# Copying a quarter of the score-maxima tiles out of PSUM with ScalarE and joining the copies on VectorE

**Profiler page.** The page is one execution under the profiler, slowest core; times in us unless marked ns, Lnnn a source line. Parts: engine busy times, 40 slices in busy tenths (PEclk is TensorE's granted clock), DMA queues, the critical chain, the costliest instruction groups (busy, mean ns, idle before and its releaser), DMA issues. The chain is left out here.

```text
span 5136.4 us, 137310 instructions
## 1 busy us (share of the span) xinstructions
PE 4503.9 (88%) x58178; PEld 1935.1 (38%) x58178; DVE 4043.2 (79%) x7628; ACT 2486.7 (48%) x2723; POOL 2074.9 (40%) x2375
## 2 busy tenths in 40 slices
PE   0005999999999999999999999999999998998998
PEld 0001344444433333333333444444444443554444
DVE  9997877777788888888887778777777761886666
ACT  0000455555555555555555555555555565662221
POOL 3205666666641111111116666666666665221000
PEclk9997899999999999999999999999999998998999
DMA  9911000000012222222220000000000002000000
GB/s 385 422 42 51 20 17 17 17 17 17 20 43 71 73 76 75 73 74 71 73 68 21 17 17 18 21 12 15 17 10 9 9 6 92 2 3 9 19 19 21
DMA packets 156221, 264.05 MB, mean 51 GB/s; under 512 B 77177, under 2 KB 103681, under 8 KB 142849
## 3 DMA queue, kind: packets, MB, share of 16 engines
q1 hardware_dynamic: 70912, 118.52, 6.9%
q0 software_dynamic: 74224, 69.66, 5.4%
q10 hardware_dynamic: 10512, 67.44, 3.2%
HBM read 144.87 MB, written 85.26 MB: 45 GB/s over the span
## 5 line engine op out<-in xcount | busy, mean ns | idle before, releaser
L374 DVE TENSOR_REDUCE mx<-M 128x1 f32<-128x512 f32 x4096 | 2701.7, 687 | 623.2 <-PE M L87 597.6
L245 ACT ACTIVATE probs<-S 128x1024 f32<-128x1024 f32 x2048 | 2098.0, 1024 | 1649.7 <-PE S L87 1637.6
L87 PE MATMUL M<-k_stack,q_stack 96*32 96x512 f16 x16384 | 1745.9, 387 | 47.5 <-DVE mx L374 26.2
L87 PE MATMUL S<-q_stack,k_stack 97*32 97x512 f16 x16384 | 1309.3, 379 | 8.5 <-PEq L1729 7.3
L1064 POOL DMA_INDIRECT gval<-in_edge_values,gidx x1024 | 972.9, 950 | 342.8 <-issue 342.8
L305 PE MATMUL O<-probs,v 128*32 128x512 f32 x8192 | 1089.5, 593 | 0.6 <-ACT o_sums L233 0.3
L316 PE MATMUL O<-probs,ones 128*32 128x512 f32 x8192 | 1089.3, 592 | 0.0
L87 PEld LDWEIGHTS M<-k_stack,q_stack 96*32 96x32 f16 x16384 | 507.2, 94 | 1014.6 <-DVE mx L374 585.5
L87 PEld LDWEIGHTS S<-q_stack,k_stack 97*32 97x32 f16 x16384 | 513.0, 97 | 819.7 <-issue 570.4
L839 POOL DMA_INDIRECT slot_table<-ev,idx x640 | 623.7, 975 | 240.5 <-issue 240.5
L635 PE MATMUL M<-mv,gmat 128*128 128x8 f32 x2 | 0.6, 357 | 406.6 <-DVE mv L612 406.6
(11 more groups left out here) (194 smaller groups left out, 2987.2 us busy)
## 6 DMA issues: line engine op xcount, KB each, us to landing
slot_table<-edge_zero ACTq DMA_DIRECT2D x64, 1024.0 KB, 19.8
edge_rc<-in_edges SPq DMA_DIRECT2D x32, 1024.0 KB, 10.2
list<-slot_table POOLq DMA_DIRECT2D x128, 256.0 KB, 3.3
slots<-slot_table POOLq DMA_DIRECT2D x128, 256.0 KB, 3.3
gval<-in_edge_values,gidx POOLq DMA_INDIRECT x1024
x_norm<-in_x SPq DMA_DIRECT2D x62, 256.0 KB
k_stack<-stage SPq DMA_DIRECT2D x384, 32.0 KB
q_stack<-stage SPq DMA_DIRECT2D x384, 32.0 KB
```

The source lines that it names most:

```text
L87: last = pe.matmul(out[r:r + D, :], stationary[:, r:r + D], moving, **flags)
L245: act.activation(t["probs"][:, (g * self.STEPS + s) % PROBS, :], t["S"][:, s % 2, :], ACT.Exp, scale=SCALE) \
L374: dve.reduce_max(t["mx8"][:, block % 2, row, kc:kc + 1], bank, AX.X).then_inc(self.m_taken, 1)
```

**Timings so far.**

| What | before |
|---|---|
| time, median of 3 runs | 5133.78 us |
| profiled execution, its own time | 5137.99 us |
| its span in the profile | 5136.4 us |
| PE busy (TensorE matmul) | 4503.9 us, 88% |
| DVE busy (VectorE) | 4043.2 us, 79% |
| ACT busy (ScalarE) | 2486.7 us, 48% |
| POOL busy (GpSimd) | 2074.9 us, 40% |

**Reference program.**

```python
x_norm = _group_norm(x, norm_w, norm_b)
qkv = jnp.einsum('oc,bchw->bohw', qkv_w, x_norm) + qkv_b[None, :, None, None]
q, k, v = ...                      # (b, heads, 4096, 32)
attn = jnp.einsum('bhid,bhjd->bhij', q, k) * scale
attn = jax.nn.softmax(attn, axis=-1)
out = jnp.einsum('bhij,bhjd->bhid', attn, v)
...
return x + proj(out)
```

**Modification.** Of the four tiles M for 128 queries each (index qt) of a head, the third (qt = 2) is now read by ScalarE: it copies the bank to SBUF as f16, scaled by 1/16, behind the exponential of the same step. VectorE joins the copy with an elementwise maximum into `best` in the next step, and reduces `best` once, after the last of 8 key blocks; the first key block is copied into `best` at once. TensorE waits for the copy (`m_copied`) or the reduction (`m_taken`), whichever reads the bank. A copied tile is the first M tile of every even step. In the prologue the normalisation of x is interleaved with the copies. A memset, a small rescaling and a smaller piece size GP in `last_edges` (a branch on overflow) come with it.

```diff
+                self.by_act.append(item[0] == "max" and item[2] % 4 == 2)
+                if self.by_act[n]:
+                    self.copy_of[item] = len(self.copy_of)
...
+    def taken(self, item):
+
+        return sum(not x for x in self.by_act[:self.index[item] + 1])
+
+    def bank_free(self, pe, n):
+
+        before = sum(self.by_act[:n - self.BANKS + 1])
+        if self.by_act[n - self.BANKS]:
+            pe.wait_ge(self.m_copied, before)
+        else:
+            pe.wait_ge(self.m_taken, n - self.BANKS + 1 - before)
+
+    def copied(self, chunk, n):
+
+        row, kc = n % 16, n // 16
+        c = self.copy_of["max", chunk, n]
+        return self.t["best"][:, row // 4, :] if kc == 0 else self.t["copies"][:, c % self.COPIES, :]
+
...
+        def copy_maxima(items):
+            for n, what in items:
+                if self.by_act[n]:
+                    c = self.copy_of[what]
+                    act.wait_ge(self.m_ready, n + 1)
+                    if c >= self.COPIES:
+                        act.wait_ge(self.c_joined, c - self.COPIES + 1)
+                    act.activation(self.copied(what[1], what[2]), self.bank(n), ACT.Identity, scale=1.0 / MROW) \
+                       .then_inc(self.m_copied, 1)
+
+        if start:
+            for n, what in self.plan[0][0]:
+                if what in self.xn_uses:
+                    while self.done_xn < min(self.xn_uses.index(what) + 2, self.xn_before(0, 0)):
+                        self.normalise_xn(act, self.done_xn)
+                        self.done_xn += 1
+                copy_maxima([(n, what)])
         for g in turns:
...
                    .then_inc(self.p_ready, 1)
+                copy_maxima(self.plan[g + 1][s])
                 if s == 1 and g > 0:
...
             kind, block = what[0], what[1]
             if n >= self.BANKS:
-                pe.wait_ge(self.m_taken, n - self.BANKS + 1)
+                self.bank_free(pe, n)
             bank = self.bank(n)
...
         t = self.t
         W = CH // self.RECIPS
 
+        def join(what):
+            c, chunk, kc, row = self.copy_of[what], what[1], what[2] // 16, what[2] // 4 % 4
+            best = t["best"][:, row, :]
+            dve.wait_ge(self.m_copied, c + 1)
+            if kc == 0:
+                dve.sem_inc(self.c_joined, 1)
+            elif kc < NCH - 1:
+                dve.wait_ge(self.c_joined, c)
+                dve.tensor_tensor(best, best, self.copied(chunk, what[2]), ALU.max).then_inc(self.c_joined, 1)
+            else:
+                dve.wait_ge(self.c_joined, c)
+                dve.tensor_tensor(best, best, self.copied(chunk, what[2]), ALU.max).then_inc(self.joins, 1)
+                self.n_joins += 1
+                dve.wait_ge(self.joins, self.n_joins)
+                dve.reduce_max(t["mx4"][:, chunk % 2, row:row + 1], best, AX.X).then_inc(self.c_joined, 1)
+
+        def take(items):
+
+            for what in self.waiting:
+                join(what)
+            self.waiting = [what for n, what in items if self.by_act[n]]
+            for n, what in items:
+                if what[0] == "row":
+                    for w in self.waiting:
+                        join(w)
+                    self.waiting = []
+                if not self.by_act[n]:
+                    item(n, what)
+
...
             if kind == "row":
 
-                dve.wait_ge(self.m_taken, n)
-                dve.reduce_max(t["mx"][:, :], t["mx8"][:, block % 2, :, :], AX.X).then_inc(self.mx_final, 1)
+                dve.wait_ge(self.m_taken, self.taken(what) - 1)
+                dve.wait_ge(self.c_joined, (block + 1) * self.COPIED)
+                last = dve.reduce_max(t["mx"][:, :], t["mx8"][:, block % 2, :, :], AX.X)
+                last.then_inc(self.joined_own, 1)
+                dve.wait_ge(self.joined_own, 2 * block + 1)
+                dve.tensor_scalar(t["mx"][:, 2::4], t["mx4"][:, block % 2, :], MROW, None, ALU.mult).then_inc(self.joined_own, 1)
+                dve.wait_ge(self.joined_own, 2 * block + 2)
...
+            self.waiting, self.n_joins = [], 0
+            dve.memset(t["mx8"][:, :, :, :], 0.0).then_inc(self.joins, 1)
+            dve.wait_ge(self.joins, 1)
+            self.n_joins += 1
+            for at in range(0, len(self.plan[0][0]), 2):
+                take(self.plan[0][0][at:at + 2])
         for g in turns:
...
-    GP = 256
+    GP = 128
...
+                "mx4": sb("mx4", [128, 2, 4], F32, l0),
+                "best": sb("best_copies", [128, 4, CH], F16, l0),
+                "copies": sb("copies", [128, Attention.COPIES, CH], F16, l0),
```

More of the change, by code:

```diff
@@ L101 @@
     AHEAD = 5
+    COPIES, COPIED = 4, NCH * 4
     SPREAD = 3 * HEADS * 16
@@ L112, in __init__ @@
         self.o_out, self.o_taken = sem("o_out"), sem("o_taken")
-        self.m_ready, self.m_taken = sem("m_ready"), sem("m_taken")
+        self.m_ready, self.m_taken, self.m_copied = sem("m_ready"), sem("m_taken"), sem("m_copied")
+        self.c_joined, self.joined_own, self.joins = sem("c_joined"), sem("joined_own"), sem("joins")
         self.mx_final, self.mrow_out, self.mrow_in = sem("mx_final"), sem("mrow_out"), sem("mrow_in")
@@ L131, in plan_all @@
         self.plan = []
+        self.by_act, self.copy_of = [], {}
         first = [[("k", 0), ("v", 0), ("q", 0), ("k", 1), ("v", 1), ("q", 1)]]
@@ L224, in scalar @@
             self.done_xn = 0
-            while self.done_xn < self.xn_before(0, 0):
-                self.normalise_xn(act, self.done_xn)
-                self.done_xn += 1
         def take_sums(g):
@@ L301, in weighted_sums @@
             if kt % QT == 0 and g % NCH == 0:
-                pe.wait_ge(self.m_taken, self.index["v", block] + 1)
+                pe.wait_ge(self.m_taken, self.taken(("v", block)))
             pe.wait_ge(self.p_ready, kt_all * 2 + 2)
@@ L363, in item @@
             if kind == "row":
-                dve.wait_ge(self.m_taken, n)
-                dve.reduce_max(t["mx"][:, :], t["mx8"][:, block % 2, :, :], AX.X).then_inc(self.mx_final, 1)
+                dve.wait_ge(self.m_taken, self.taken(what) - 1)
[5 more added lines that the diff above has]
+                dve.wait_ge(self.joined_own, 2 * block + 2)
+                dve.sem_inc(self.mx_final, 1)
                 if block > 0:
@@ L413, in vector @@
         if start:
-            for n, what in self.plan[0][0]:
-                item(n, what)
+            self.waiting, self.n_joins = [], 0
[4 more added lines that the diff above has]
+                take(self.plan[0][0][at:at + 2])
         for g in turns:
@@ L423, in vector @@
                         normalise(g - 1)
-                for n, what in self.plan[g + 1][s]:
-                    item(n, what)
+                take(self.plan[g + 1][s])
                 if beside:
@@ L446, in spread @@
             j = u % self.STAGES
-            sp.wait_ge(self.m_taken, self.index[kind, block] + 1)
+            sp.wait_ge(self.m_taken, self.taken((kind, block)))
             if kind == "k":
@@ L461, in shift_row @@
         def shift_row(g):
-            sp.wait_ge(self.m_taken, self.index["row", g] + 1)
+            sp.wait_ge(self.m_taken, self.taken(("row", g)))
             sp.dma_start(t["qs"][96:97, g % self.QS, :, :].rearrange("p h q -> p (h q)")
@@ L479, in store @@
         def store(g):
-            sp.wait_ge(self.m_taken, self.index["proj", g] + 1)
+            sp.wait_ge(self.m_taken, self.taken(("proj", g)))
             sp.dma_start(columns(self.mid, g), t["res"][:, g % 2, :]).then_inc(self.stored[g % 2], 16)
```

**Forecast.** The prediction took TensorE to bound the attention. It summed 99 us of copy waits and 44 us in last key blocks, less 10 us in the prologue, to 133 us slower: 5260 us, range 5085 to 5385 us.

**Effect.** The edit cost 4.6% of the run time.

The changed kernel takes 5367.74 us (median of 4 runs, 5364.26 to 5371.05) against 5132.88 us, a ratio of 1.0457 with a 95% interval from 1.0439 to 1.0475: 234.9 us more.

The account below looks back on a forecast made before the run.

Parts of the forecast that it names:

- sum of 133 us: Whole kernel: 99 us of copy waits plus 44 us in last key blocks, less 10 us of prologue, slower.
- its way to the other side: Copy ends just in time, waits vanish, 0.1 us relief in each of 640 steps plus prologue: 5065 us; faster 0.19.
- TensorE bounds the attention; the relief of VectorE buys next to nothing outside turns 8 to 17: Attention, 3000 to 3500 us: TensorE busy 492.06 of 500 us, VectorE 396.59, so sparing 1024 of 4096 reductions gains little.
- The copied bank comes back 0.25 us late at most, 0.16 us as an estimate: Even steps: M tile waits for ScalarE's copy in some 28 of 32 pairs, 4.5 us a turn, 99 us over 22.
- Extra q, k, v and projection tiles absorb the wait: Step pairs with extra tiles: no wait for the copy there, leaving some 28 of 32 pairs a turn that wait.
- A join, a full reduction and then the next M tile: 0.5 us, four times a turn, 44 us: Last key block: VectorE's join, wait and full reduction delay the next M tile 0.5 us, 44 us over 22 turns.
- In turns 8 to 17 relief and new waits cancel: Turns 8 to 17, VectorE busy 433.88 of 500 us: its relief offsets the new waits, so nothing enters the sum.
- 10 us gained in the prologue: Prologue: the relief of VectorE saves about 10 us, taken off the sum.

**Why the prediction had the side right and half of the size.**

The prediction was 5260 us, slower, with a range from 5085 to 5385 us; the time was 5367.74 us. The direction held, and the range held by 17 us. The sum of 133 us (which makes 5267 us of 5133.78, given as 5260; its way to the other side, 640 x 0.1 + 10, makes 5060, given as 5065) was little more than half of the 235 us, and several of its terms missed, in both directions, so that part of what it got right is errors that offset each other.

The main cause of the measured outcome: work that was meant to spare VectorE was put into places where TensorE waits for VectorE. Keeping ScalarE's copies but taking the joins and the reductions of the joined tiles off VectorE gave 5194.0 us, so 174 of the 235 us are that work. Its dearest place is the end of a turn, where the last join (0.41 us), the full reduction of the joined tile (0.69 us) and a rescaling stand in line before TensorE can transpose the maxima: the step takes 5.19 us for 3.33 us, and after it TensorE's clock is halved in 22 of 31 turns, which by itself is worth an estimated 46 us (the turns that kept the clock against those that lost it). With no copies in the last key block, the joins and reductions otherwise kept, the kernel took 5289.8 us, 78 us less, with that step at 3.59 us and none of those losses of clock.

- "TensorE bounds the attention; the relief of VectorE buys next to nothing outside turns 8 to 17": right in the main. VectorE had 247.6 us less to do. What came back lies nearly all in steps 9, 11, 12 and 15, about where VectorE also takes the reciprocals (0.94 us each): 11.6 us outside turns 8 to 17, 17.8 us within them.
- "The copied bank comes back 0.25 us late at most, 0.16 us as an estimate": right in mechanism, too large in size. A plain pair of steps (an even one and the next, without an extra tile) went from 3.47 to 3.53 us, 0.06 us; with copies of half the width (378 ns for 592 ns) it was 3.46 us again. The copy starts 0.92 us after the exponential starts, ends at 1.51, and the M tile starts at 1.56 us. The 0.25 us came from a step at the start of a turn, where the M tile starts 1.31 us after the exponential (3302.19 - 3300.88). In the plain steps of the kernel before it starts at about 1.50 us, so only 0.06 us is left to wait:

```profile
3020.12 1.02 ACT L245 ACTIVATE probs<-S 128x1024 f32<-128x1024 f32 x1 [0.71 <-PE S L87]
...
3021.63 0.39 PE L87 MATMUL M<-k_stack,q_stack 96*32 96x512 f16 x4
```

- "Extra q, k, v and projection tiles absorb the wait": wrong, the reverse. Such a tile is a third M tile in the same step and wants the copied bank then, not a step later. The timeline of the changed kernel in a projection step:

```profile
3161.69 1.02 ACT L283 ACTIVATE probs<-S 128x1024 f32<-128x1024 f32 x1 [0.77 <-PE S L87]
...
3162.61 0.59 ACT L267 ACTIVATE copies<-M 128x512 f16<-128x512 f32 x1
...
3163.26 1.07 PE L87 MATMUL M<-o_t,proj_w 128*32 128x512 f32 x8 [0.32 <-ACT copies L267]
```

and of the kernel before:

```profile
3000.75 1.02 ACT L245 ACTIVATE probs<-S 128x1024 f32<-128x1024 f32 x1 [0.71 <-PE S L87]
...
3001.82 1.04 PE L87 MATMUL M<-o_t,proj_w 128*32 128x512 f32 x8
```

  The tile starts 1.57 us after the exponential for 1.07 us. The step grew from 2.59 to 3.11 us, and with the narrower copy it took 2.89 us. Three of the four such steps of a turn cost 37.6 us over the kernel; the fourth, step 12, got 5.8 us shorter, which leaves 31.8 us.
- "A join, a full reduction and then the next M tile: 0.5 us, four times a turn, 44 us": the step that failed most. It holds for the first heads (steps 54 and 55 took 3.86 us for 3.47 us; without the full reduction 3.53 us). For the last head the same work doesn't stand ahead of an M tile but ahead of the finished maxima, which nothing can run past: 1.86 us in the row step (5.19 - 3.33), and the lost clock on top. Steps 52 to 63 cost 144.6 us over all 32 turns.
- The clock was no term of the sum. The attention went from 6.8 us to 102.4 us at half clock. Steps 59 to 63, which grew by 39.7 us, grew by 3.5 us with no copies in the last key block. The Trainium skill, page TensorE: Matmul & The Clock Gate, section "What's actually happening", has it that "the default state is throttled, and activity releases the throttle"; the trace agrees, with a granted clock of 0.51 right behind 3.70 us in which TensorE was busy for 1.11 us, and 1.00 where it had been busy for 2.23 us.
- "In turns 8 to 17 relief and new waits cancel": wrong, these turns took 129.3 us for 121.2 us each. With the copies alone they would have all but cancelled (121.8 us). It is the join that doesn't fit there: beside the table reductions of 0.68 us a plain pair took 3.62 us on average with the joins and 3.53 us without. Most pairs take 3.53 us with the joins too; where a table reduction and a join fall together ahead of an M tile's reduction, the pair takes 3.73 us and the next one 3.80 us. The timeline of the changed kernel at the end of such a pair:

```profile
1608.53 0.69 DVE L448 TENSOR_REDUCE mx<-M 128x1 f32<-128x512 f32 x1 [0.99 <-PE M L87]
...
1609.14 0.68 DVE L970 TENSOR_REDUCE t_edge<-list 128x4 f32<-128x512 f32 x1
...
1609.73 0.42 DVE L407 TENSOR_TENSOR best_copies<-best_copies,copies 128x512 f16<-128x512 f16 x1
...
1610.07 1.28 DVE L448 TENSOR_REDUCE mx<-M 128x1 f32<-128x512 f32 x2
1610.69 1.02 ACT L283 ACTIVATE probs<-S 128x1024 f32<-128x1024 f32 x1 [0.71 <-PE S L87]
...
1610.80 0.40 PE L87 MATMUL M<-k_stack,q_stack 96*32 96x512 f16 x4 [0.16 <-DVE mx L448]
```

  VectorE is busy without a gap from 1608.53 to 1611.35, and the M tile at 1610.80 waits for one of its reductions.
- "10 us gained in the prologue": wrong. It ended 8.4 us later; with the copies alone it ended 1.2 us earlier than before (551.2 us for 552.4 us), so the joining work took it. Which wait in the prologue it lengthens stays open.

**What to carry to other kernels.**

When one engine is relieved by a second, price the joining work not by its length but by what waits right behind it: here 88 us of small reductions on an engine with 29% of its time free cost 88 us of the kernel. Look first at the places where a pipeline drains (the end of a turn, a step with an additional tile), not at the steady pair, which told 0.06 us of a loss that was on average 0.23 us a pair (234.9 us over 1024 pairs). With two banks, a tile read by an engine that has a 1 us operation ahead of it holds its bank for nearly the sum of both (here until 1.51 us after the start of a 1.02 us exponential, with a copy of 0.59 us).

**What the runs showed of the hardware.**

- An idle time of TensorE that grew from 1.20 to 2.60 us cost more than the 1.40 us: in 22 of 31 turns a stretch at half clock followed, at an idle time of 1.88 us (without the full reductions) in 14 of 31, and at 1.48 us (no copies in the last key block) in none. The idle times are those of one turn's row step in each kernel. Why some turns kept their clock and others didn't is not shown.
- The reduction of the joined tile takes 0.69 us though it is f16 in SBUF, as long as the f32 tile from PSUM (688 ns), while the f16 join of two such tiles takes 0.41 to 0.42 us. The Trainium skill, page VectorE: DVE Perf Modes, section "The perf-mode tier table", rates `tensor_reduce` at 1x for bf16, f32 and PSUM alike, and `tensor_tensor` at 2x for bf16 in SBUF. The trace agrees for the reduction, and with f16 for the join: a `tensor_tensor` of the same 128x512 in f32, with one operand in PSUM, takes 681 ns in this kernel (L1658).
- ScalarE begins the copy 0.92 us after an exponential that the trace shows as 1.02 us long, so the two together take 1.51 us, not 1.61.
